# Scale chains of x's quantiser, both variances and most steps of h on GpSimd in a cross-attention and ternary feed-forward kernel

**Trace summary.** One profiled execution on the slowest core, in us unless ns is written; L12 is line 12 of the kernel. 1 busy time (PEld: TensorE's weight loads), 2 busy tenths in 40 slices (PEclk: granted clock), 3 DMA queues, 4 the chain that ended last, 5 costly groups with the idle time before them and its releaser, 6 DMA issues.

```text
span 149.5 us, 3189 instructions
## 1 busy us (share of the span) xinstructions
PE 133.8 (89%) x942; PEld 104.5 (70%) x942; DVE 128.1 (86%) x303; ACT 121.5 (81%) x410; POOL 108.0 (72%) x148
## 2 busy tenths in 40 slices
PE   4988999999999999999986999678489999999782
PEld 4976969799999899899986878224155445545571
DVE  0159689898897999997999778999999999999972
ACT  3049997999999899989967997889668899999840
POOL 7047244599999999999774982589958888886520
DMA  4999999600000000000000000033345646764422
GB/s 118 289 349 402 383 363 381 209 7 0 0 2 0 0 4 0 0 0 4 0 0 4 4 0 0 0 70 70 70 105 145 105 115 162 144 107 113 107 91 85
DMA packets 22065, 14.98 MB, mean 100 GB/s; under 512 B 14305, under 2 KB 20642, under 8 KB 22050
## 3 DMA queue, kind: packets, MB, share of 16 engines
q1 hardware_dynamic: 21842, 14.68, 34.1%
q10 hardware_dynamic: 208, 0.12, 0.3%
HBM read 9.29 MB, written 2.10 MB: 76 GB/s over the span
## 4 chain that ended last, share of the span: by engine, by line
PE 31%; POOL 24%; DVE 22%; ACT 9%; issue 6%; DMA 4%; POOLq 1%; SPq 1%; DVEq 0%; ACTq 0%
PE bank L1069 9%; PE bank L1103 6%; PE bank L963 6%; POOL probs L326 5%; POOL xt_lo L343 5%; DMA wv_sb<-wv 4%; ACT expd L474 4%; DVE h_amax L827 3%; POOL xt_sb L350 3%; DVE h_sb L822 3%; PE bank L946 2%; POOL xt_hi L341 2%; POOL w_sb L363 2%; DVE a_lo L770 2%; POOL rstd L318 2%
## 5 line engine op out<-in xcount | busy, mean ns | idle before, releaser
L474 ACT ACTIVATE expd<-bank,exp_bias,rstd 128x77 f32<-128x77 f32 x128 | 51.3, 437 | 2.1 <-DVE exp_bias L635 2.1
L1069 PE MATMUL bank<-w_q,xq_t 128*128 128x512 bf16 x128 | 32.4, 379 | 1.9 <-ACT xq_t L545 1.3
L474 ACT ACTIVATION_READ_ACCUMULATOR expd<-bank,exp_bias,rstd 128x1 f32 x128 | 28.9, 226 | 0.0
L379 POOL TENSOR_SCALAR h_rounded<-h_sb,h_mul 128x1024 f32<-128x1024 f32 (+1 forms) x16 | 17.7, 1106 | 13.2 <-DVE h_mul L842 12.8
L326 POOL TENSOR_TENSOR probs<-expd,inv_sum 128x512 f32<-128x512 f32 x16 | 16.9, 1054 | 10.1 <-DVE inv_sum L640 10.1
L527 ACT ACTIVATE g_relu<-bank 128x512 f32<-128x512 f32 x32 | 19.0, 595 | 6.0 <-PE bank L1069 6.0
L822 DVE TENSOR_TENSOR h_sb<-bank,g_sq 128x512 f32<-128x512 f32 x32 | 21.8, 680 | 0.1
L991 PE MATMUL bank<-bw_hi,pt_hi 128*128 128x256 f32 x80 | 20.5, 291 | 1.2 <-DVE x_sb L660 1.1
L533 ACT ACTIVATE g_sq<-g_relu 128x512 f32<-128x512 f32 x32 | 20.2, 632 | 1.1
L991 PE MATMUL bank<-bw_lo,pt_hi 128*128 128x256 f32 x80 | 19.8, 284 | 0.0
L1069 PEld LDWEIGHTS bank<-w_q,xq_t 128*128 128x128 bf16 x128 | 11.5, 98 | 11.6 <-issue 2.0
(11 more groups left out here) (106 smaller groups left out, 291.1 us busy)
## 6 DMA issues: line engine op xcount, KB each, us to landing
xt_sb<-x_t SPq DMA_DIRECT2D x4, 512.0 KB, 10.8
x_sb<-x SPq DMA_DIRECT2D x8, 256.0 KB, 9.1
out<-x_sb SPq DMA_DIRECT2D x16, 128.0 KB, 2.0
w_sb<-wg_t SPq DMA_DIRECT2D x1, 1024.0 KB, 10.3
w_sb<-wu_t SPq DMA_DIRECT2D x1, 1024.0 KB, 14.0
w_sb<-wd_t SPq DMA_DIRECT2D x1, 1024.0 KB, 15.4
wq_sb<-wq_t SPq DMA_DIRECT2D x1, 512.0 KB, 5.5
wo_sb<-wo SPq DMA_DIRECT2D x1, 512.0 KB
```

What stands on the lines that cost most here:

```text
L379: pool.tensor_scalar(h_rounded[:, u, 0:n], h_sb[:, u, 0:n], h_mul[:, u:u + 1], MAGIC, ALU.mult, ALU.add).then_inc(hr_done, 1)
L474: last = act.activation(expd[:, u, h * CTX:(h + 1) * CTX], ps[:, col:col + CTX], ACT.Exp, bias=exp_bias[:, u, h:h + 1], scale=rstd[:, bass ...
L1069: last = pe.matmul(ff_place(t, f)[m], xq_t[:, u, k, :], w_q[:, 2 * m + k, f * HF:(f + 1) * HF], start=(k == 0), stop=(k == KD - 1))
```

**Old kernel.**

| what | before |
|---|---|
| measured time, median | 151.58 us |
| the profiled execution's own time | 151.69 us |
| its span | 149.5 us |
| TensorE busy | 133.8 us (89%) |
| VectorE busy | 128.1 us (86%), 303 instructions |
| ScalarE busy | 121.5 us (81%) |
| GpSimd busy | 108.0 us (72%), 148 instructions |
| chain that ended last | PE 31%, POOL 24%, DVE 22%, ACT 9%, issue 6%, DMA 4% |

**Computes.**

```
x = x + xattn(layernorm(x), ctx)           # x: 2 x 1024 x 256, 8 heads, 77 context rows
x = x + ffn(layernorm(x))

act_quant(x):    s = 127 / max(max|x| of the row, 1e-5);  round(x*s) / s
weight_quant(w): s = 1 / max(mean|w|, 1e-5);  clip(round(w*s), -1, 1) / s
bitlinear(x, w) = act_quant(x) @ weight_quant(w).T
ffn(x): g = bitlinear(x, w_gate); u = bitlinear(x, w_up)      # 256 -> 1024
        h = square(relu(g)) * u
        return bitlinear(h, w_down)                           # 1024 -> 256
```

**Patch.** GpSimd now computes the variance plus epsilon ahead of each of its power instructions (four times 128x4, twice 128x8). The scale chain of each half is four small instructions on GpSimd (maximum times 1/std, floor and 1/127, square, cube), two reciprocals on VectorE, and three more small ones on GpSimd. The weights' factors are folded into per-row constants ahead. The step of h is on GpSimd for tiles 0 to 14; tile 15's stays on VectorE, and all reciprocals do. The first two roundings of x go from VectorE to GpSimd (its step 12), and GpSimd's roundings and narrowings of weight chunks 3 to 5 come one or two steps later, as do the clips of chunks 3 to 5 on VectorE.

```diff
 def invert_std(g):                                   # GpSimd
     tiles = slice(g * XG, (g + 1) * XG)
+    pool.wait_ge(stats_done, (g + 1) * XG // 2)
+    pool.tensor_scalar(var_eps[:, tiles], stats[:, tiles, 2], 1.0 / D, LN_EPS, ALU.mult,
+                       ALU.add).then_inc(ve_done, 1)
     pool.wait_ge(ve_done, g + 1)
     pool.tensor_tensor(rstd[:, tiles], var_eps[:, tiles], minus_half[:, tiles], ALU.pow).then_inc(rstd_done, 1)
...
+def x_steps(half):                                   # GpSimd
+    tiles = half_of(half)
+    pool.wait_ge(xamax_done, (half + 1) * PER_BATCH // 2)
+    pool.wait_ge(rstd2_done, half + 1)
+    pool.tensor_tensor(x_step[:, tiles], x_amax[:, tiles], rstd2[:, tiles], ALU.mult).then_inc(xcoef, 1)
+    pool.wait_ge(xcoef, 4 * half + 1)
+    pool.tensor_scalar(x_step[:, tiles], x_step[:, tiles], Q_EPS, 1.0 / QMAX, ALU.max, ALU.mult).then_inc(xcoef, 1)
+    pool.wait_ge(xcoef, 4 * half + 2)
+    pool.tensor_tensor(x_cube[:, tiles], x_step[:, tiles], x_step[:, tiles], ALU.mult).then_inc(xcoef, 1)
+    pool.wait_ge(xcoef, 4 * half + 3)
+    pool.tensor_tensor(x_cube[:, tiles], x_cube[:, tiles], x_step[:, tiles], ALU.mult).then_inc(xcoef, 1)
+
+def x_muls(half):
+    pool.wait_ge(xinv_done, 2 * half + 1)
+    pool.tensor_tensor(x_mul[:, tiles], x_inv[:, tiles], rstd2[:, tiles], ALU.mult).then_inc(xmul_done, 1)
+
+def h_units(half):
+    pool.wait_ge(xinv_done, 2 * half + 2)
+    pool.tensor_scalar(h_unit_down[:, tiles], x_cube[:, tiles], w_gain_down[:, 0:1], 1.0, ALU.mult, ALU.mult)...
+    pool.tensor_scalar(h_least[:, tiles], x_cube_inv[:, tiles], w_least[:, 0:1], 1.0, ALU.mult, ALU.mult)...
...
+def step_h(t, u):                                    
+    pool.wait_ge(hamax_done, t + 1)
+    if t % PER_BATCH == 0:
+        pool.wait_ge(least_done, t // PER_BATCH + 1)
+    if t >= 2:
+        pool.wait_ge(yunit_done, t - 1)
+    pool.tensor_scalar(h_step[:, u:u + 1], h_amax[:, u:u + 1], h_least[:, bass.ds(t, 1)], 1.0 / QMAX,
+                       ALU.max, ALU.mult).then_inc(hstep_done, 1)
...
-NARROW_IN = {7: 0, 8: 1, 10: 2, 11: 3, 14: 5}        # and chunk 4 in step 12
-ROUND_IN = {6: 0, 7: 1, 8: 2, 10: 3, 12: 4, 13: 5}
+NARROW_IN = {7: 0, 8: 1, 10: 2, 12: 3, 14: 4, 16: 5}
+ROUND_IN = {6: 0, 7: 1, 8: 2, 11: 3, 13: 4, 15: 5}
...
+if t == 10: x_steps(0)
+if t == 11: x_muls(0)
+if t == 12: round_x(0, 0); round_x(1, 1)
+if t == 13: pool.wait_ge(w_scaled, 2); h_units(0)
...
+step_h(1, 1)
 round_x(4, 0)
 round_h(1, 1)
 narrow_h(1, 1, 0)
+step_h(2, 0)
 round_x(5, 1)
 invert_std2(1)
+x_steps(1)
 for t in range(2, TILES):
     round_h(t, t % 2)
     if t < FIRST_LATE: narrow_h(t, t % 2, t // 2)
+    if t + 1 < LAST: step_h(t + 1, (t + 1) % 2)
+    if t == 2: x_muls(1); h_units(1)
     if inside(t + 4): round_x(t + 4, t % 2)
...
-                                                     # VectorE: gather_stats, add_eps, x_scaled, x_floored,
-                                                     # x_inverted, x_units, h_units, h_floor, round_x, step_h
+def invert_x(half):                                  # VectorE, ends its steps 10 and (feed-forward) 2
+    dve.wait_ge(xcoef, 4 * half + 2)
+    dve.reciprocal(x_inv[:, tiles], x_step[:, tiles]).then_inc(xinv_done, 1)
+    dve.wait_ge(xcoef, 4 * half + 4)
+    dve.reciprocal(x_cube_inv[:, tiles], x_cube[:, tiles]).then_inc(xinv_done, 1)
```

More of the change, by code:

```diff
@@ L123, in build @@
         w_tmp = sb("w_tmp", [P, 2])
+        w_gain_down = sb("w_gain_down", [P, 1])
+        w_least = sb("w_least", [P, 1])
         x_amax = sb("x_amax", [P, TILES])
@@ L127, in build @@
         x_mul = sb("x_mul", [P, TILES])
-        x_step2 = sb("x_step2", [P, TILES])
-        h_unit = sb("h_unit", [P, TILES])
+        x_cube = sb("x_cube", [P, TILES])
+        x_cube_inv = sb("x_cube_inv", [P, TILES])
         x_rounded = sb("x_rounded", [P, 2, D])
@@ L186, in build @@
         xc_done, xamax_done = sem("xc_done"), sem("xamax_done")
-        xcoef, least_done = sem("xcoef"), sem("least_done")
+        xcoef, xinv_done, xmul_done = sem("xcoef"), sem("xinv_done"), sem("xmul_done")
+        hunit_done, least_done = sem("hunit_done"), sem("least_done")
         xr_done, xqt_done, xqt_copied = sem("xr_done"), sem("xqt_done"), sem("xqt_copied")
@@ L352, in centre, with half_of @@
                                    ALU.subtract).then_inc(xc_done, 1)
+            def half_of(half):
+                return slice(half * PER_BATCH, (half + 1) * PER_BATCH)
             def invert_std2(half):
-                tiles = slice(half * PER_BATCH, (half + 1) * PER_BATCH)
+                tiles = half_of(half)
+                pool.wait_ge(stats2_done, (half + 1) * PER_BATCH // 2)
+                pool.tensor_scalar(var_eps2[:, tiles], stats2[:, tiles, 2], 1.0 / D, LN_EPS, ALU.mult,
+                                   ALU.add).then_inc(ve2_done, 1)
                 pool.wait_ge(ve2_done, half + 1)
@@ L358, in invert_std2 @@
                                    ALU.pow).then_inc(rstd2_done, 1)
+            def x_steps(half):
+                tiles = half_of(half)
+                pool.wait_ge(xamax_done, (half + 1) * PER_BATCH // 2)
+                pool.wait_ge(rstd2_done, half + 1)
+                pool.tensor_tensor(x_step[:, tiles], x_amax[:, tiles], rstd2[:, tiles], ALU.mult).then_inc(xcoef, 1)
+                pool.wait_ge(xcoef, 4 * half + 1)
+                pool.tensor_scalar(x_step[:, tiles], x_step[:, tiles], Q_EPS, 1.0 / QMAX, ALU.max,
+                                   ALU.mult).then_inc(xcoef, 1)
+                pool.wait_ge(xcoef, 4 * half + 2)
[3 more added lines that the diff above has]
+            def x_muls(half):
+                tiles = half_of(half)
+                pool.wait_ge(xinv_done, 2 * half + 1)
+                pool.tensor_tensor(x_mul[:, tiles], x_inv[:, tiles], rstd2[:, tiles], ALU.mult).then_inc(xmul_done, 1)
+            def h_units(half):
+                tiles = half_of(half)
+                pool.wait_ge(xinv_done, 2 * half + 2)
+                pool.tensor_scalar(h_unit_down[:, tiles], x_cube[:, tiles], w_gain_down[:, 0:1], 1.0, ALU.mult,
+                                   ALU.mult).then_inc(hunit_done, 1)
+                pool.tensor_scalar(h_least[:, tiles], x_cube_inv[:, tiles], w_least[:, 0:1], 1.0, ALU.mult,
+                                   ALU.mult).then_inc(least_done, 1)
             def round_w(n):
@@ L388, in narrow_h @@
                                    ALU.add).then_inc(hq_done, 1)
+            def step_h(t, u):
[6 more added lines that the diff above has]
+                                   ALU.max, ALU.mult).then_inc(hstep_done, 1)
             def round_x(t, u):
                 one = bass.ds(t, 1)
-                pool.wait_ge(xqt_done, t - 1)
+                if t % PER_BATCH == 0:
+                    pool.wait_ge(xmul_done, t // PER_BATCH + 1)
+                if t >= 2:
+                    pool.wait_ge(xqt_done, t - 1)
                 pool.tensor_scalar(x_rounded[:, u, :].unsqueeze(1), xc_sb[:, one, :], x_mul[:, one], MAGIC, ALU.mult,
@@ L423, in _ @@
                     invert_std2(0)
+                if t == 10:
+                    x_steps(0)
+                if t == 11:
+                    x_muls(0)
+                if t == 12:
+                    round_x(0, 0)
+                    round_x(1, 1)
                 if t == TILES - 2:
-                    pool.wait_ge(least_done, 1)
                     round_x(2, 0)
@@ L432, in _ @@
                     pool.wait_ge(w_scaled, 1)
-                if t == 12:
+                if t == 13:
                     pool.wait_ge(w_scaled, 2)
+                    h_units(0)
                 if t in ROUND_IN:
                     round_w(ROUND_IN[t])
-                if t == 12:
-                    narrow_w(4)
                 if t == TILES:
+                    step_h(0, 0)
                     round_h(0, 0)
                     narrow_h(0, 0, 0)
+            step_h(1, 1)
             round_x(4, 0)
@@ L450, in _ @@
                     narrow_h(t, t % 2, t // 2)
-                if t == 4:
-                    pool.wait_ge(least_done, 2)
+                if t + 1 < LAST:
+                    step_h(t + 1, (t + 1) % 2)
+                if t == 2:
+                    x_muls(1)
+                    h_units(1)
                 if inside(t + 4):
@@ L548, in unit_y @@
             def unit_y(t, u):
+                if t % PER_BATCH == 0:
+                    act.wait_ge(hunit_done, t // PER_BATCH + 1)
                 act.wait_ge(hstep_done, t + 1)
@@ L592, in ln_stats @@
                     pair_stats(pair)
-                gather_stats(g)
             def pair_stats(pair):
@@ L601, in pair_stats @@
                              x_sb[:, both, :].rearrange("p t d -> p d t")).then_inc(stats_done, 1)
[L603 to L606, removed]
             def centre_q():
@@ L667, in residual_stats @@
                              x_sb[:, both, :].rearrange("p t d -> p d t")).then_inc(stats2_done, 1)
```

(52 more changed lines are left out.)

**Outcome.** The edit cost 1.7% of the run time.

The changed kernel takes 154.19 us (median of five runs, 153.28 to 156.84) against 151.58 us before on the same chip: ratio 1.0168, 95% interval 1.0132 to 1.0203. A gain of 2.1 us was forecast, and 2.6 us were lost. Some executions fall into a slower group, 1.5% or more above the fastest of the same kernel; medians here are over all executions, ratios and their intervals over the others alone. The timelines therefore have 1.8 us of loss to account for, not 2.6 us.

What follows compares the result with a forecast made beforehand. VectorE was taken to bound 70 to 80 us and the steady feed-forward, where GpSimd becomes the limit. Terms -2.2 + 0.5 - 0.9 + 0.7 = -1.9 us, with -0.2 in the tail -2.1 us: 149.5 us, range 147.6 to 151.8.

Steps and rivals of the forecast that it cites:

- -2.2 us on freeing VectorE between 70 and 80 us: Attention part: VectorE keeps two reciprocals, both early roundings of x leave, tile 14's exps start some 2.2 us earlier.
- +0.5 us on GpSimd's variance instructions: GpSimd, full from 30 to 70 us: three small variance instructions join, estimated at 0.2 us each, costing 0.5 us.
- the dense stretch behind the first rounding of h, +0.7 us: GpSimd, 95.2 to 109.1 us: takes second chain and variance (1.9 us) and h steps, drops 1.9 us idle; 0.7 us lost.
- -0.9 us in the steady feed-forward: Steady feed-forward: VectorE falls to 2.79 us, GpSimd limits at 2.93 us; about ten tiles gain 0.09 us each.
- The way to slower: Tiny GpSimd instructions cost 0.45 us with wait, tile 3.16 us, dense stretches +2 us, near 153 us; over 2% slower: 0.06.

**Why the prediction was wrong.**

**The main cause.** The kernel became 1.68% slower (1.0132 to 1.0203) because GpSimd, which executes in order, got about 4 us of small work and waits at the start of the feed-forward part: steps of h, and the scale chain of x's second half. From the first rounding of h to that of tile 6 the kernel took 25.26 us instead of 21.47 us, 3.8 us more, and the attention part had gained only 1.5 us. With both parts put back on VectorE the distance from the first rounding of h to the last one fell from 52.08 to 49.29 us, 2.8 us of the 3.8 us, and the ratio to 0.9986 (0.9968 to 1.0003). With both on GpSimd the ratio was 1.0168 in the changed kernel, and 1.0211 (1.0087 to 1.0336) in its form with plain copies in place of the transposing transfers of h, in which all the experiments were run. Another 0.86 us belongs to a weight chunk that was moved back (below), and the 48.43 us that are left are nearly the 48.28 us of the kernel before.

Either part alone put back did nearly as much: 49.66 us and 0.9988 (0.9943 to 1.0033) for the steps, 49.45 us and 0.9995 (0.9950 to 1.0041) for the chain. The gains do not add up. That either one shortens the queue enough for those who wait for it fits this, but it is not shown alone: TensorE's clock stayed full in the profile with the steps put back, and no run separates its share.

**Right: the first half's chain was slow on VectorE and on the path.** The prediction put -2.2 us on freeing VectorE between 70 and 80 us and +0.5 us on GpSimd's variance instructions, -1.7 us together. From tile 1's normalisation to the first rounding of h the distance fell from 69.83 to 68.36 us, 1.47 us, and it stayed between 68.4 and 68.6 us in all seven experiments. Neither term was right by itself: with the variances and the chain in GpSimd's queue, tile 11's normalisation came 1.32 us later (45.59 us after tile 1's, against 44.27 us), where 0.5 us had been priced, so 2.8 us were gained behind it. That the two errors nearly cancel is luck. A small instruction on GpSimd was estimated at 0.2 us; eight elements took 0.20 to 0.27 us, two of the first half 0.39 and 0.44 us, and the step of h 0.29 us.

**Wrong: the dense stretch behind the first rounding of h, +0.7 us.** This term was mis-sized most: +2.48 us by tile 4, +3.8 us by tile 6. The prediction counted 1.9 us for the chain and the variance and so some 0.7 us for steps of h, and subtracted 1.9 us of idle time that GpSimd had before. Busy times from the first rounding of h to tile 4's, in the kernel before and in the changed one (columns PE, PEld, DVE, ACT, POOL, clock, DMA share, GB/s):

```profile
95.19:110.62 15.43, 10.36 (x59) 4.80 (x58) 15.03 (x35) 12.14 (x26) 13.10 (x15) 1.00 0.31 72
...
93.36:111.27 17.91, 11.19 (x50) 4.88 (x48) 12.96 (x23) 11.21 (x25) 16.09 (x26) 0.81 0.25 51
```

GpSimd's work grew by 2.99 us (13.10 to 16.09 us), near the 2.6 us that were counted, but its idle time fell by only 0.51 us (2.33 to 1.82 us): the step that failed is the 1.9 us of idle time that the new work was to fill. By tile 6 another 1.3 us were lost. Three things were left out.
- Each dependent small instruction starts 0.28 to 0.35 us after the one before (starts at 103.07, 103.37, 103.72, 104.00 us, then h's rounding at 104.30 us): four of them hold the queue 1.23 us, of which 0.86 us is busy.
- The queue now also waits for VectorE where it did not: 0.42 us for h's maximum and 0.38 us for the reciprocals of the chain, in the middle of work that others wait for.
- The end of the queue was not followed to its reader. The rounding of x's tile 6 started 14.5 us after the first rounding of h, and TensorE, 1.41 us idle for it before, stood 3.15 us. Its clock was then granted at 0.50 (1.2 GHz), and four matmuls of 512 columns took 1.91 us instead of 1.03 us; VectorE, which in the kernel before has no wait in its timeline there, waited 0.80 us twice for squares that came late, and GpSimd 0.62 and 0.63 us for VectorE. With nothing changed but that rounding moved ahead, ratio 1.0088 (1.0051 to 1.0125) was measured, and 1.4 us of the 3.8 us came back; the clock stayed full in that profile, so this may hold some of the clock's cost too.

**Missed: the weight chunks that were moved back.** The prediction did not price the later clip of chunk 5. TensorE waits for all six chunks ahead of its feed-forward step 1, though only the down product, a step later, reads chunks 4 and 5, and it stood 3.38 us there. With GpSimd's queue long this was hidden: with the wait alone moved one step later the ratio was 1.0137 (1.0082 to 1.0193), and TensorE stood 4.61 us for x instead. It was not free, though. With both parts back on VectorE the first half's gain still did not show (0.9986), and with the wait moved as well it did: 150.23 us, 0.9922 (0.9880 to 0.9964), 0.86 us less between the first and the last rounding of h.

**Wrong: -0.9 us in the steady feed-forward.** The prediction gave VectorE 2.79 us a tile without the step, and GpSimd 2.93 us with it, as the new limit. GpSimd's own sum came out so: tiles alternate between 2.94 and 3.12 us, for an average of 3.05 us against 3.03 us before. In a longer one GpSimd's step of h starts 0.1 us later than in a shorter one, just behind VectorE's maximum of h, and VectorE waits 0.24 us for a square. VectorE was not the only engine near its limit: TensorE was 2.98 and ScalarE 2.78 us busy of 3.00 us before. Which wait of this loop over two tiles comes first was not tried.

**The way to slower was named with the wrong size.** The prediction's other side was 0.45 us a small instruction with its wait, 3.16 us a tile and dense stretches 2 us longer, near 153 us. The stretch did grow, by 3.8 us, but the steady tile took 3.05 us and the small instructions there 0.20 to 0.31 us; the time went into the order, the waits and TensorE.

**What to carry to other kernels.**

Price a move between engines by the order of the receiving engine, not by its busy share: list what stands behind the new work, who reads the last of it and how long that reader would stand still. When two changes each bring back nearly all of a loss, look for one queue that has become too long: here shortening it at either place was nearly enough. A wait that gives nothing when removed may still be worth removing once the longer wait behind it is gone: try it again there.

**What was not expected of the hardware.**

- A small VectorE instruction beside a running GpSimd instruction often ended with it. In the kernel before, VectorE's products on 128x8 that began at 72.20 and 74.14 us ended at 73.05 and 75.09 us; GpSimd's instructions of that moment ended at 73.03 and 75.07 us:

```profile
71.98 1.05 POOL L368 TENSOR_SCALAR w_q<-w_sb 128x1024 bf16<-128x1024 f32 x1
...
74.02 1.05 POOL L326 TENSOR_TENSOR probs<-expd,inv_sum 128x512 f32<-128x512 f32 x1 [0.99 <-DVE inv_sum L640]
```

  The chain's instructions of 0.46, 0.64 and 0.98 us ended in the same way, at 70.71, 72.04 and 77.65 us beside GpSimd's ends at 70.69, 72.01 and 77.64 us, while the reciprocal at 72.09 us, beside the same GpSimd instruction as the square, took 0.19 us. The square that took 0.85 us there took 0.12 us in the second half, where it began at 106.19 us and GpSimd's instruction ended at 106.30 us. So these lengths go with GpSimd's instructions and not with the arithmetic; no run tried it by itself. The Trainium skill, "GPSIMD Engine Reference", section 8, says that the two engines share SBUF interfaces and contend when a VectorE instruction has two SBUF inputs or runs in a 2-port mode; these rows agree for the two products.
- Stops of nearly the same length did not always cost the clock. Behind TensorE's stop of 3.36 to 3.38 us for the weights the clock was granted at 0.50 to 0.57 in the next 2 us in four of the profiled executions, and at 1.00 in two others; a stop of 2.78 us kept 1.00, and one of 4.61 us was followed by 0.50 for over 5 us.
